# x1 by a second transfer of x, out rows on ScalarE, low part of the attention rows on VectorE, two bias additions as bf16 products of ones on TensorE, and a new order of the steps

## What was changed

Five steps of GpSimd go elsewhere or are done in another way:

- x1 is no longer copied from x_in; SyncE transfers x a second time, straight into x1 (`keep_x`).
- q + b_diff and f + b2 are dropped as passes. TensorE adds the bias into the bank that holds the product: two bf16 matmuls of 128x256 for each (ones times a bias tile whose rows 0 to 2 hold the vector in three bf16 parts), so four more matmuls in a round. The tile is built once, in the first round, by a chain of small VectorE instructions (`split_biases`).
- The low part of the attention rows, a_ylo, is one VectorE instruction of 128x512.
- The out rows, x2 + n, become two ScalarE activations of 128x256, with gain 1 + rstd and offset -mean*rstd; three small GpSimd instructions on 128x2 make these.

ORDER is a new list, and WARM_AT (extra matmuls in the fill and the drain) has new entries.

```diff
             def next_x(b):
                 sp.wait_ge(*a_normed(b))
                 sp.sem_inc(passed.sem, 1)
-                sp.wait_ge(*a_kept(b))
+                sp.dma_start(xin[:, :, :], x_rows[b + 1]).then_inc(x_in.sem, 16)
+
+            def keep_x(b):
+                sp.wait_ge(*b_kept(b - 1))
                 sp.sem_inc(passed.sem, 1)
-                sp.dma_start(xin[:, :, :], x_rows[b + 1]).then_inc(x_in.sem, 16)
+                sp.wait_ge(*b_normed(b - 1))
+                sp.sem_inc(passed.sem, 1)
+                sp.dma_start(x1[:, :, :], x_rows[b]).then_inc(a_kept.sem, 16)
...
-            def b_qb_(b):
-                pool.wait_ge(*b_normed(b))
-                if not first(b):
-                    pool.wait_ge(*b_o(b - 1))
-                add_bc(qb[:, :, :], qc[:, 0:TT, :], b_diff_bc).then_inc(b_qb.sem, 1)
...
-            def b_fb2_(b):
-                pool.wait_ge(*b_fput(b))
-                add_bc(qb[:, :, :], b_f0[:, :, :], b2_bc).then_inc(b_fb2.sem, 1)
...
-            def c_ob_(b):
-                pool.wait_ge(*c_normed(b))
-                if not first(b):
-                    pool.wait_ge(*out_done(b - 1))
-                nc.gpsimd.tensor_tensor(ob[:, :, :], x2, c_norm, ALU.add).then_inc(c_ob.sem, 1)
+            def c_obs_(b):
+                pool.wait_ge(*c_rstd(b))
+                if not first(b):
+                    pool.wait_ge(*c_ob(b - 1))
+                pool.sem_inc(passed.sem, 1)
+                nc.gpsimd.tensor_scalar(c_gain[:, :], c_rs[:, :], 1.0, None, ALU.add).then_inc(c_obs.sem, 1)
+                nc.gpsimd.tensor_tensor(c_offset[:, :], c_mv[:, :, 0], c_rs[:, :], ALU.mult).then_inc(c_obs.sem, 1)
+                pool.wait_ge(*c_obs(b, 2))
+                pool.sem_inc(passed.sem, 1)
+                nc.gpsimd.tensor_scalar(c_offset[:, :], c_offset[:, :], -1.0, None, ALU.mult).then_inc(c_obs.sem, 1)
...
+            def c_ob_(b):
+                act_e.wait_ge(*c_obs(b))
+                if not first(b):
+                    act_e.wait_ge(*out_done(b - 1))
+                for t in range(TT):
+                    act_in(ob[:, t, :], x2[:, t, :], ACT.Identity, bias=c_offset[:, t:t + 1], scale=c_gain[:, t:t + 1]) \
+                        .then_inc(c_ob.sem, 1)
...
+            def a_ylo_(b):
+                dve.wait_ge(*a_yhi(b))
+                low(flat(a_tr[1][:, :, :]), flat(a_norm[:, :, :]), flat(a_tr[0][:, :, :]), a_ylo)
...
+            def split_biases(vectors):
+
+                rest, rows_ = c_h2[:, :], c_rden[:, :]
+                done = itertools.count(1)
+                for n, vec in enumerate(vectors):
+                    part = bias_bf[:, n, :]
+                    for k in range(3):
+                        if k < 2:
+                            nc.vector.tensor_copy(part, rest if k else vec).then_inc(bias_set.sem, 1)
+                            dve.wait_ge(bias_set.sem, next(done))
+                        if k == 0:
+                            ts(rows_, part, ident[:, 0:1], None, ALU.mult).then_inc(bias_set.sem, 1)
+                        elif k == 1:
+                            stt(rows_, part, ident[:, 1:2], rows_, ALU.mult, ALU.add).then_inc(bias_set.sem, 1)
+                        else:
+                            stt(part, rest, ident[:, 2:3], rows_, ALU.mult, ALU.add).then_inc(bias_set.sem, 1)
+                        dve.wait_ge(bias_set.sem, next(done))
+                        if k < 2:
+                            tt(rest, rest if k else vec, part, ALU.subtract).then_inc(bias_set.sem, 1)
...
             def b_vq_(b):
                 dve.wait_ge(*b_vput(b))
-                dve.wait_ge(*b_qb(b))
-                tt(flat(qb[:, :, :]), b1[:, :], flat(qb[:, :, :]), ALU.add).then_inc(b_vq.sem, 1)
+                dve.wait_ge(*b_bias(b))
+                dve.wait_ge(*b_normed(b))
+                tt(flat(qb[:, :, :]), b1[:, :], flat(qc[:, 0:TT, :]), ALU.add).then_inc(b_vq.sem, 1)
...
             def b_o_(b):
                 dve.wait_ge(*b_down(b))
-                dve.wait_ge(*b_fb2(b))
-                tt(flat(b_f0[:, :, :]), b1[:, :], flat(qb[:, :, :]), ALU.add).then_inc(b_o.sem, 1)
+                dve.wait_ge(*b_fput(b))
+                tt(flat(b_f0[:, :, :]), b1[:, :], flat(b_f0[:, :, :]), ALU.add).then_inc(b_o.sem, 1)
...
+            def b_bias_(b):
+                pe.wait_ge(*b_vput(b))
+                if first(b):
+                    pe.wait_ge(bias_set.sem, 14)
+                for t in range(TT):
+                    last = mm(b1[:, t * D:(t + 1) * D], ones_bf[:, :], bias_bf[:, 1, :], start=False, stop=True,
+                              skip_group_check=True)
+                last.then_inc(b_bias.sem, 1)
...
+                    if j == 0:
+                        if first(b):
+                            pe.wait_ge(bias_set.sem, 14)
+                        for t in range(TT):
+                            mm(b1[:, t * D:(t + 1) * D], ones_bf[:, :], bias_bf[:, 0, :], start=t == 0, stop=False,
+                               skip_group_check=True)
```

More of the change, by code:

```diff
@@ L1 @@
 from contextlib import ExitStack
+import itertools
 import numpy as np
@@ L44 @@
 ORDER = """
[L45 to L54, removed]
@@ L55 @@
-a_val c_idx a_qout b_diff b_frstd+ b_dtp c_put++ c_gu_1+ b_rtp a_rstd a_ylo+ c_rank b_log c_gu_2+ c_gtp_0+
-c_sel a_ktp b_vq b_sid c_gtp_1+ a_state b_rstd b_fd c_idxput b_orstd+ c_tanh_0+ a_kout b_ratio c_gate_0+
-a_phi_q a_phi_k b_dput c_gate_1+ b_rput c_w6 a_csum a_kq c_gtlo_0+ c_tanh_1+ a_den a_vput
+c_w2 b_fput+ b_fmean+ a_kput+ c_gtlo_1++ a_score_0+ c_hsc+ a_mask+ a_dput+ c_hput+ a_sput+ b_hhi+ c_h2rms++
+b_fnormed+ c_y++ b_htp+ c_qk+ c_w7 a_scput_0+ c_qkput+ b_up_0+ c_hx++ a_scput_1+ b_hlo+ a_score_1+ c_v+
@@ new lines @@
+a_att_0+ a_scput_2+ c_obs+ b_gelu_0+ a_scput_3+ c_pick+ b_ghi_0+ b_up_1+ b_kept+ a_mean c_w1 c_vput+ b_gelu_1+
+c_w3 a_scput_4+ c_score+ b_ghi_1+ b_down_0+ b_up_2+ b_gelu_2+ c_w4 a_att_1+ b_up_3+ a_scput_5+ a_scput_6+
+a_scput_7+ b_glo_0+ b_down_1+ c_max_0+ b_glo_1+ b_down_2+ a_dinv+ a_y+ c_w8 b_ghi_2+ a_yhi+ b_glo_2+ b_frstd+
+b_down_3+ b_gelu_3+ c_etp_0+ b_ghi_3+ a_proj+ c_etp_1+ a_ylo+ b_v a_tp c_w9 c_exp_0+ c_put++ c_exp_1+ c_exp_2+
+c_max_1+ c_max_2+ c_max_3+ c_etput_0+ b_glo_3+ c_etp_2+ c_etp_3+ c_dtp+ c_exp_3+ c_etput_1+ c_w0 c_dbc+ c_att+
@@ new lines @@
+a_normed b_o+ a_q b_omean+ c_xo+ b_onormed+ c_etput_2+ c_etput_3+ a_rstd a_done+ b_mean b_done+ b_bias c_w5
+a_thi b_orstd+ c_sbc c_dput+ b_tanhk c_h2tp+ c_dinv+ b_tanhq a_k c_gu_0+ c_mean b_normed a_tlo c_keep+ a_val
+c_o+ c_normed c_rscore c_h2put+ b_vput a_qout b_pnorm b_diff c_h2lo+ c_rank c_idx c_gu_1+ c_h2sq+ c_sel b_dtp
+b_rtp c_gu_2+ c_h2hi+ b_sid b_vq b_log c_idxput b_ratio c_gtp_0+ b_rstd c_rstd c_tanh_0+ a_kout a_ktp b_dput
+b_rput c_gate_0+ c_gtp_1+ b_fd a_phi_q c_tanh_1+ a_phi_k c_gate_1+ c_w6 a_csum a_kq c_ff_0+ b_sexp a_state
@@ L58 @@
+c_gthi_0+ a_den c_rms1 c_gthi_1+ c_gtlo_0+ a_vput c_ff_1+ c_ob c_ht
 """.split()
@@ L64 @@
 WEIGHTS_AT = {(0, "c_w0"): 2, (0, "a_qout"): 1, (0, "c_w1"): 1, (1, "c_w2"): 1, (1, "c_w3"): 1, (1, "c_w4"): 2, (1, "c_w5"): 1, (1, "c_w6"): 1, (1, "c_w7"): 1, (1, "c_w8"): 1, (1, "c_w9"): 1}
-WARM_AT = {(0, 'a_q'): 2, (0, 'a_ktp'): 3, (0, 'a_state'): 1, (1, 'a_score_0'): 2, (1, 'a_score_1'): 5, (1, 'a_att_0'): 1, (1, 'a_proj'): 7, (1, 'a_tp'): 1, (1, 'a_q'): 1, (1, 'b_dtp'): 1, (1, 'b_rtp'): 2, (2, 'a_score_0'): 2, (2, 'b_htp'): 1, (2, 'b_up_0'): 2, (2, 'a_att_0'): 1, (2, 'b_up_3'): 1, (2, 'b_v'): 1, (2, 'a_q'): 1, (2, 'c_sbc'): 1, (2, 'c_idx'): 9, (3, 'c_ht'): 3, (16, 'c_idx'): 3, (16, 'b_fd'): 3, (17, 'b_htp'): 2, (17, 'b_up_1'): 2, (17, 'c_etp_0'): 1, (17, 'c_etp_2'): 2, (17, 'c_etp_3'): 1, (18, 'c_ht'): 1, (18, 'c_score'): 1, (18, 'c_etp_0'): 4, (18, 'c_etp_1'): 1, (18, 'c_etp_2'): 2, (18, 'c_etp_3'): 1}
+WARM_AT = {(0, 'a_q'): 1, (0, 'a_ktp'): 3, (0, 'a_state'): 1, (1, 'a_score_0'): 2, (1, 'a_score_1'): 5, (1, 'a_att_0'): 3, (1, 'a_proj'): 7, (1, 'a_q'): 1, (1, 'b_sid'): 1, (2, 'a_score_0'): 1, (2, 'b_up_0'): 2, (2, 'a_att_0'): 1, (2, 'a_q'): 1, (2, 'c_sbc'): 4, (2, 'c_idx'): 1, (2, 'b_sid'): 1, (16, 'c_gu_2'): 1, (17, 'b_up_1'): 2, (17, 'b_up_3'): 1, (17, 'c_etp_1'): 1, (17, 'c_etp_2'): 2, (17, 'c_etp_3'): 1, (18, 'c_score'): 1, (18, 'c_etp_0'): 4, (18, 'c_etp_1'): 1, (18, 'c_etp_2'): 2, (18, 'c_etp_3'): 1}
 WARM_START = 14
@@ L138, in decoder @@
         iota_bf = sb("iota_row_bf", [P, P], BF16)
+        bias_bf = sb("biases", [P, 2, D], BF16)
         token_bf = sb("token_bf", [P, TT], BF16)
@@ L239, in decoder @@
         c_ms = sb("c_ms", [P, TT])
+        c_gain = sb("c_gain", [P, TT])
+        c_offset = sb("c_offset", [P, TT])
         c_r1 = rows[:, :, 2 * D]
@@ L274, in decoder @@
                                                sig("out_stored", 16))
-        a_mean, a_rstd, a_normed, a_kept = sig("a_mean", 2 * TT), sig("a_rstd", 2), sig("a_normed", TT), sig("a_kept")
+        a_mean, a_rstd, a_normed, a_kept = sig("a_mean", 2 * TT), sig("a_rstd", 2), sig("a_normed", TT), sig("x_kept", 16)
```

(44 more changed lines are left out.)

## The program it belongs to

```python
# x: (16, 256, 256) after reshaping by batch; per batch row of 256 tokens, D = 256, f32
x1 = x + proj(causal_linear_attention(layernorm(x)))        # 16 heads, phi = elu + 1
q  = layernorm(x1);  k = v = ctx
p_q, p_k = prob(q), prob(k)                                 # tanh*0.499+0.5, normalised
attn = softmax(-((p_q - p_k) @ (log p_q - log p_k).T) / 16)
f  = (v - attn @ v) @ W_diff.T + b_diff + q
m  = gelu(layernorm(f) @ W1.T + b1) @ W2.T + b2
x2 = x1 + layernorm(m + f) * ln_g + ln_b
n  = layernorm(x2)                                          # out row = x2 + n, except selected tokens
sel = top_k(n @ w_router, 128)
out = x2 + n;  out[sel] = x2[sel] + ffn_block(n[sel])       # softmax attention + gated MLP
```

## Where the time went without the edit

| what | value |
|---|---|
| time, median of 3 | 922.85 us |
| the profiled execution: time, span | 919.85 us, 918.0 us |
| PE / DVE / ACT / POOL busy over the span | 817.0 / 725.8 / 577.3 / 301.5 us |
| busy between 450 and 506 us | PE 52.40, DVE 48.00, ACT 39.61, POOL 19.65 us of 56.00 |
| one round: the step b_o starts at 453.96 us and, a round later, at 505.67 us | 51.7 us |
| chain that ended last, by engine | PE 35%, DVE 22%, issue 17%, POOL 11%, ACT 10%, DMA 3% |

### Profiler output for the unedited kernel

The page is one execution under the profiler, slowest core; times in us unless marked ns, Lnnn a source line. Parts: engine busy times, 40 slices in busy tenths (PEclk is TensorE's granted clock), DMA queues, the critical chain, the costliest instruction groups (busy, mean ns, idle before and its releaser), DMA issues.

```text
span 918.0 us, 21136 instructions
## 1 busy us (share of the span) xinstructions
PE 817.0 (89%) x7222; PEld 705.6 (77%) x7222; DVE 725.8 (79%) x1609; ACT 577.3 (63%) x1550; POOL 301.5 (33%) x443
## 2 busy tenths in 40 slices
PE   6788798999989898999989898999989898988875
PEld 4567578888888788888888788888888788867654
DVE  5767778888898979888897979888897979766452
ACT  5363449576666849576675849576675848564742
POOL 0031515234251525234251524234251524224121
PEclk8789899999999999999999999999999999999999
DMA  8310101111020101101020101101020101101010
GB/s 292 84 47 1 59 24 47 41 35 48 6 81 6 57 29 46 40 29 51 6 80 6 57 29 46 40 29 51 6 80 6 57 29 46 30 2 46 6 53 7
DMA packets 26871, 39.82 MB, mean 43 GB/s; under 512 B 2256, under 2 KB 18768, under 8 KB 26832
## 3 DMA queue, kind: packets, MB, share of 16 engines
q1 hardware_dynamic: 23344, 28.74, 9.4%
q0 software_dynamic: 2048, 6.30, 2.3%
q10 hardware_dynamic: 1440, 4.28, 1.4%
HBM read 24.62 MB, written 14.70 MB: 43 GB/s over the span
## 4 chain that ended last, share of the span: by engine, by line
PE 35%; DVE 22%; issue 17%; POOL 11%; ACT 10%; DMA 3%; POOLq 1%; SPq 0%; DVEq 0%; ACTq 0%
PE bank L1117 10%; DVE a_s L867 4%; PE bank L1239 3%; ACT w_raw_or_stage_c L712 3%; PE bank L1221 2%; DMA x_in<-in_x 2%; PE bank L1301 2%; ACT L712 2%; PE bank L1309 2%; PE bank L1401 2%; PE bank L1279 2%; PE bank L1385 2%; PE bank L1396 2%; POOL f_rs L436 1%; DVE prob L908 1%
## 5 line engine op out<-in xcount | busy, mean ns | idle before, releaser
L675 ACT ACTIVATE prob<-bank,b_folded 128x256 f32<-128x256 f32 x128 | 53.8, 471 | 111.4 <-PE bank L1117 111.2
L867 DVE TENSOR_TENSOR a_s<-bank,const 128x512 f32<-128x512 f32 x112 | 72.6, 685 | 40.0 <-PE bank L1239 21.7
L712 ACT ACTIVATE w_raw_or_stage_c<-bank,c_nmax 128x128 f32<-128x128 f32 x256 | 91.7, 406 | 3.2 <-DVE c_nmax L1037 3.0
L451 POOL TENSOR_TENSOR a_tr_lo<-a_norm,a_tr_hi 128x512 fp32r<-128x512 f32 x16 | 20.6, 1285 | 141.2 <-ACT a_tr_hi L562 141.2
L712 ACT ACTIVATION_READ_ACCUMULATOR w_raw_or_stage_c<-bank,c_nmax 128x1 f32 x256 | 62.7, 245 | 0.0
L784 DVE TENSOR_TENSOR b_s_lo<-prob,b_s_hi 128x512 fp32r<-128x512 f32 x64 | 44.9, 701 | 17.3 <-ACT b_s_hi L562 17.3
L427 POOL TENSOR_TENSOR q_bias<-b_f,vectors_by_row 128x512 f32<-128x512 f32 x16 | 20.6, 1285 | 114.4 <-DVE b_f L933 114.4
L1037 DVE TENSOR_REDUCE c_nmax<-bank 128x4 f32<-128x512 f32 x64 | 41.1, 685 | 21.0 <-PE bank L1401 21.0
L857 DVE RECIPROCAL a_e<-a_e 128x512 f32<-128x512 f32 x16 | 53.5, 3346 | 0.0
L537 POOL DMA_INDIRECT out<-w_raw_or_stage_c,row_of_slot_out x16 | 17.5, 1091 | 95.9 <-DVE w_raw_or_stage_c L1085 95.9
L1117 PE MATMUL bank<-b_s_hi,w_mlp_hi 128*128 128x256 f32 x256 | 45.1, 298 | 2.7 <-ACT prob L675 1.4
(11 more groups left out here) (254 smaller groups left out, 2729.2 us busy)
## 6 DMA issues: line engine op xcount, KB each, us to landing
token_rows<-norm_x_rms SPq DMA_DIRECT2D x16, 513.0 KB, 4.0
x_in<-in_x SPq DMA_DIRECT2D x16, 256.0 KB, 3.0
qc<-in_ctx SPq DMA_DIRECT2D x16, 256.0 KB, 2.7
b_f<-in_ctx_t SPq DMA_DIRECT2D x16, 256.0 KB, 2.7
out<-w_raw_or_stage_c SPq DMA_DIRECT2D x16, 256.0 KB, 2.2
w_raw_or_stage_c<-in_w ACTq DMA_DIRECT2D x4, 512.0 KB, 5.9
w_raw_or_stage_c<-in_w_gu ACTq DMA_DIRECT2D x4, 341.0 KB, 3.1
w_raw_or_stage_c<-in_w_a SPq DMA_DIRECT2D x2, 384.0 KB, 4.6
```

What stands on the lines that cost most here:

```text
L675: act_in(prob[:, 2 * (j % 2) + n, :], b0[:, n * T:(n + 1) * T], ACT.Gelu, bias=b1p[:, f:f + 1]).then_inc(b_gelu.sem, 1)
L712: act_in(c_e[g % 2][:, j * R:(j + 1) * R], C_SCORES[g][:, j * R:(j + 1) * R], ACT.Exp, bias=c_nmax[:, n:n + 1], accum_out=c_den[:, head:he ...
L867: tt(heads(A_MASKED[t][n][:, :]), heads(A_SCORES[n][:, :]), tri.unsqueeze(1).broadcast_to([P, 4, P]), ALU.mult).then_inc(a_scput.sem, 1)
```

## Forecast, written ahead of the run

TensorE was taken as nearest to a limit, busy 52.4 of 56 us. A net 1.1 us per round gave some 18 us, less 4 us for the fill: 923 - 18 + 4 is 909, stated as 910 us, range 897 to 927 us.

## Measured

New time over old: 0.9738, so faster.

| | before | after |
|---|---|---|
| time, median (before: 4 runs; after: 4 runs) | 922.73 us | 898.97 us |
| ratio, 95% interval | | 0.9738 (0.9698 to 0.9778) |
| profiled execution: span | 918.0 us | 897.5 us |
| first b_o starts at | 91.2 us | 97.0 us |
| one round, over all 15 (first to last b_o) | 51.61 us | 49.83 us |

The forecast was 910 us, with 897 to 927 as its range. The last four rows say where the time came from in the profiled executions, where b_o is the sum that ends the MLP of stage b: 15 rounds won 26.6 us, the fill up to the first b_o gave 5.8 us back, and the drain 0.3 us. The rounds are not alike: the ten inner ones, in which TensorE's granted clock was 1.00 in both kernels, won 1.57 us each, and the five outer ones together 10.9 us. By the second b_o the kernel after was only 0.9 us late (144.8 and 143.9 us).

The account below looks back on a forecast made before the run.

Parts of the forecast that it names:

- VectorE gets back 2 to 2.5 us per round: VectorE instructions beside GpSimd passes speed up by this much; less 0.7 us for the low part, net about 1.5 us.
- TensorE's waits for kT, the row index and the selection, 1.8 us per round, lose 1.3 us: TensorE waits just behind the slowed VectorE instructions, 14.2 us in eight rounds; 1.3 us per round expected to go.
- About 1 us lies directly on the chain, the pass for f + b2: GpSimd pass ahead of the reciprocal root of the second norm; direct chain and order together were counted at 0.3 us.
- Net 1.1 us per round: Gain per round: 1.3 us of waits and 0.3 us by chain and order, against 0.5 us of added matmuls.
- The bias products, 0.5 us: Four added bf16 matmuls per round on TensorE: at most 0.8 us, taken as 0.5 us because pipelined.
- ScalarE 0.9 us: Work added to ScalarE by the change, about 0.9 us, where it was said to have room.
- The bias tile costs 4 us in the fill: The chain of small instructions building the tile stands in the fill and was to cost about 4 us.
- 16 to 18 rounds, 18 us: The net gain of 1.1 us per round, taken over 16 to 18 rounds, was to give some 18 us.

## Looking back

### Why the prediction held, and where its sum was off

The time, 898.97 us against 910 forecast, lies in the range, near its low end: the sign and the mechanism were right, the size came to about twice (23.8 us won, 13 forecast).

**Main cause.** In the kernel before, GpSimd's passes over 128x512 held up the VectorE instructions beside them: the difference of the probabilities took 1.45 us and its log ratio 1.27, where each takes 0.69 alone. This was in the one stretch of the round in which VectorE's work for both the gated MLP and attention has to be done before TensorE can go on. With the passes gone that work takes 10.1 us and fits under TensorE's own 10.6 us; TensorE's waits for VectorE there vanish, and an inner round (the mean of the middle ten of fifteen) goes from 51.71 to 50.14 us. With q + b_diff, the out rows and the copy of x1 put back on GpSimd in the otherwise changed kernel, the same work took 12.9 us, an inner round 52.28 us, and the ratio to the kernel before was 0.998 instead of 0.974.

- *"VectorE gets back 2 to 2.5 us per round"*: right. Its busy time fell from 725.8 to 708.4 us although the low part (0.69 us per round, 11 us) and the bias tile (6 us) came to it, about 34 us in 16 rounds.
- *TensorE's waits for kT, the row index and the selection, 1.8 us per round, lose 1.3 us*: under-sized. All three vanished, and so did those for c_hT and b_f, 8.9 us more in eight rounds. New ones are short, the longest group being for ScalarE's exponentials, 7.7 us in eight to nine rounds. In sum TensorE is idle 1.6 us per round instead of 3.6 (waits in 200 to 750 us, over the rounds in it).
- *"About 1 us lies directly on the chain, the pass for f + b2"*, of which the sum took 0.3 us together with the order: right as a reading of the kernel before, where the pass stands in the chain with 1.08 us ahead of the root of the second norm, but it was not worth that. VectorE's wait for that root fell from 0.9 to 0.3 us per round. That pass on GpSimd again, with that for the low part, cost 0.50 us per inner round together and brought the root 0.4 us later; passes that nothing reads, one in each of their two places, cost 0.12 us together beside three others.
- *Net 1.1 us per round*: this is the step that failed in size; measured are 1.57 us in the inner rounds, and 1.78 us over all fifteen. With the moves alone, in the old order, an inner round won only 0.51 us, half of what the sum had for moves and order together. The order alone made an inner round 0.40 us longer (ratio 1.0015), but on top of the moves it is worth 1.06 us. In the new order TensorE no longer waits for c_hT, the row index and the MLP's sum b_f; with the old steps, waits for the gate product, c_h, the selection, kT and the log ratio stood in their place, 12.9 us in eight rounds, and of these the moves left only that for c_h, 1.4 us. A sum over the moves can't hold that product of both.
- *The bias products, 0.5 us*: four matmuls, 0.77 us of busy time per round, near the bound of 0.8 us, and no harm that shows: TensorE had 3.6 us of idle time per round, and its busy time stayed the same. *ScalarE 0.9 us*: 2 activations of 0.64 us, 1.28 us, no harm either.
- *The bias tile costs 4 us in the fill*: it took 6.0 us of VectorE there, and the first sum of the MLP's output came 5.8 us later. That the two figures are so near is chance: the order alone brought this sum 5.9 us earlier, so the moves cost 11.7 us up to it. By the next one the change was only 0.9 us behind the kernel before.
- *16 to 18 rounds, 18 us*: the 15 rounds between the first and the last such sum won 26.6 us, 10.9 of them in the five outer ones, of which the sum had nothing of their own. Less 5.8 us for the fill and 0.3 for the drain, 20.5 us are left in the profiled executions.

What I hadn't seen: with the out rows on ScalarE, x1 + ln_b on GpSimd must wait for them, and that takes a fourth pass out of the stretch. Three passes of 128x512 that nothing reads, put on GpSimd in the changed kernel with x1 + ln_b where the change had put it, cost 0.44 us per inner round; the three real ones put back (q + b_diff, the out rows, the copy of x1), with x1 + ln_b beside phi of q, 2.14 us. That this pass makes much of the difference is read from the timelines (phi of q 0.69 and 1.86 us); no run moves it alone. Left open also is how far real and idle passes differ in what they read and write; an idle pass took 1.05 us, a real one 1.29, the copy 0.78.

The Trainium skill, "SBUF — State Buffer", in "Who interferes with whom", says that a VectorE instruction with two SBUF inputs contends with a GpSimd instruction that reads SBUF, and that one with at most one SBUF input, outside the two-port modes, does not. The trace agrees: in the kernel with those three steps put back, the log ratio (both inputs in SBUF) took 1.16 us beside the pass for the out rows, 0.69 without, while the sum of a PSUM bank and q_bias, beside that same pass, took 0.68 us, its time without any pass.

### What to carry to other kernels

Before a pass is given to an engine that seems idle, look in the timeline at what runs beside it: the same pass is free in one place of a round and costs its neighbour's time in another. Ask of each stretch which engine carries it, and by how much: 10.1 us of VectorE under 10.6 us of TensorE is free, 12.9 us made an inner round 2.14 us longer. Price a VectorE instruction caught by a pass at what is left of the pass. And where several steps move together with an order, run both alone: here the moves won 1.3%, the order nothing (ratio 1.0015), and both 2.6%.

### What the runs showed of the hardware

- Beside a GpSimd pass, VectorE's instructions of 128x512 with both inputs in SBUF took 0.9 to 1.9 us instead of 0.69. In the eight cases read (three in the kernel before, three with three steps put back, one each with the moves in the old order and with three idle passes) they ended 0.54 to 0.55 us behind the end of the GpSimd instruction.
- Two 128x128 bf16 comparisons (one tensor input and a scalar per partition) took 0.41 us with no GpSimd instruction beside them, 0.91 beside an add of 128x256, 1.23 beside one pass of 128x512, and 1.98 beside such a pass and that add; so such instructions are hit too, though short.
- GpSimd pays as well: the add of 128x256 took 0.74 us beside other work in the changed kernel, and 1.21 us in the kernel before, beside VectorE's difference of the probabilities.
- A bf16 matmul of 128x256 with a stationary tile of ones showed 0.27 us, and a pair of them 0.38 us.
